# A first column block of 768 columns instead of a narrow last one, in a graph kernel of two layers

**Profile.** How to read it: one execution, slowest core, us unless ns; L and a number is a source line. 1 busy time by engine, 2 the same in 40 slices (tenths; PEclk the granted TensorE clock), 3 DMA queues, 4 the chain that set the end, 5 groups by cost and what they waited for, 6 DMA issues and landing times.

```text
span 650.4 us, 9649 instructions; the slowest of 8 cores (648.7 to 650.4 us)
## 1 busy us (share of the span) xinstructions
PE 642.5 (99%) x3592; PEld 334.0 (51%) x3592; DVE 467.2 (72%) x828; ACT 357.7 (55%) x769; POOL 100.6 (15%) x127
## 2 busy tenths in 40 slices
PE   8899999999999999999999999999999999999998
PEld 3344444444444444444445865555555555555556
DVE  5997697776865245655736888899999997798041
ACT  5886995664685542434251757566577565664010
POOL 3655253232355210000000000000000000000000
DMA  8997679999899520875553575002211000000001
GB/s 247 318 314 238 178 191 296 280 258 307 249 300 292 140 82 1 182 156 114 113 86 109 128 201 115 1 1 48 49 50 33 1 1 1 0 2 1 1 0 53
DMA packets 69711, 83.57 MB, mean 128 GB/s; under 512 B 30496, under 2 KB 37792, under 8 KB 69664
## 3 DMA queue, kind: packets, MB, share of 16 engines
q1 hardware_dynamic: 69664, 82.95, 47.0%
HBM read 75.27 MB, written 0.85 MB: 117 GB/s over the span
## 4 chain that ended last, share of the span: by engine, by line
PE 82%; ACT 5%; DVE 5%; DMA 4%; issue 2%; SPq 1%; POOL 0%; DVEq 0%; POOLq 0%
PE z_ps L1760 34%; PE z_ps L1560 32%; PE o_ps L1641 9%; PE o_ps L1864 4%; DMA m_reg<-adjT_in 4%; ACT junk L1310 3%; DVE bst L737 2%; PE z_ps L1864 1%; ACT s_reg L1295 1%; DVE h_reg L742 1%; DVE own_reg L761 1%; SPq L546 0%; PE c_ps L1656 0%; ACT h_reg L1299 0%; PE c_ps L1823 0%
## 5 line engine op out<-in xcount | busy, mean ns | idle before, releaser
L1760 PE MATMUL z_ps<-h_reg,x_reg 128*128 128x416 f16 x1248 | 221.7, 339 | 0.0
L1760 PEld LDWEIGHTS z_ps<-h_reg,x_reg 128*128 128x128 f16 x1248 | 121.3, 98 | 96.8 <-issue 1.2
L1560 PE MATMUL z_ps<-x_reg,h_reg 128*128 128x512 fp8e4 x592 | 131.0, 379 | 0.5 <-DVE m_reg L849 0.5
L1560 PE MATMUL z_ps<-m_reg,h_reg 128*128 128x512 fp8e4 (+1 forms) x528 | 95.1, 337 | 0.8 <-POOL h_reg L710 0.7
L1560 PEld LDWEIGHTS z_ps<-x_reg,h_reg 128*128 128x128 f16 x592 | 57.4, 98 | 69.0 <-issue 0.8
L1412 ACT ACTIVATE h_reg<-m_reg 128x832 f16<-128x832 f32 x52 | 46.6, 895 | 49.3 <-PE z_ps L1760 30.0
L1641 PE MATMUL o_ps<-m_reg 128*128 128x512 f16 x312 | 71.2, 379 | 0.0
L1403 ACT ACTIVATE m_reg<-o_ps,dot_junk 128x416 f32<-128x416 f32 x104 | 66.4, 689 | 6.4 <-PE o_ps L1683 3.4
L1560 PEld LDWEIGHTS z_ps<-m_reg,h_reg 128*128 128x128 f16 x528 | 50.1, 97 | 38.0 <-issue 1.7
L725 POOL TENSOR_TENSOR m_reg<-m_reg 128x416 f32<-128x416 f32 x4 | 5.2, 1288 | 361.4 <-DVE m_reg L1043 361.4
L1025 DVE TENSOR_TENSOR h_reg<-m_reg,h_reg 128x832 f16<-128x832 f32 x52 | 53.2, 1023 | 10.0 <-ACT h_reg L1412 9.2
(11 more groups left out here) (210 smaller groups left out, 775.6 us busy)
## 6 DMA issues: line engine op xcount, KB each, us to landing
m_reg<-adjT_in SPq DMA_DIRECT2D x48, 512.0 KB, 10.1
s_reg<-adjT_in SPq DMA_DIRECT2D x30, 512.0 KB, 9.8
s_reg<-W_in SPq DMA_DIRECT2D x36, 256.0 KB, 9.9
s_reg<-x_in SPq DMA_DIRECT2D x26, 256.0 KB, 5.4
x_reg<-x_in SPq DMA_DIRECT2D x12, 512.0 KB, 13.8
h_reg<-adjT_in SPq DMA_DIRECT2D x10, 416.0 KB, 5.6
x_reg<-a_in SPq DMA_DIRECT2D x4, 512.0 KB, 9.2
m_reg<-adjT_in SPq DMA_DIRECT2D x7, 256.0 KB, 4.5
```

Of the source, the lines that this page charges most:

```text
L1560: mm = nc.tensor.matmul(z_ps[:, k, 0:width(n)], h0[:, 2 * p + u, s, k * P:(k + 1) * P], a_buf(g)[:, u, 0:width(n)], start=p == 0 and u == ...
L1760: mm = nc.tensor.matmul(z_ps[:, k, 0:OWN], h1[:, 2 * p + u, hs, k * P:(k + 1) * P], hl_ring[:, q % HL_RING, ps, u], start=q in starts and ...
```

**Starting point.**

- median of 3 runs: 652.23 us (651.84 to 652.61)
- profiled execution: 652.24 us, span 650.4 us
- cores: 648.7 to 650.4 us
- PE busy: 642.5 us (99%), 3592 matmuls
- DVE busy: 467.2 us (72%)
- ACT busy: 357.7 us (55%)
- POOL busy: 100.6 us (15%)
- DMA: 83.57 MB, mean 128 GB/s
- HBM read: 75.27 MB

**Reference program.**

```python
# x (3327, 512) f32, adj (3327, 3327) 0/1, about 1% ones and the diagonal
def _L0_gnn_ref(input_features, adj, W, b):
    A = (adj != 0).astype(input_features.dtype)
    hidden = input_features @ W + b
    deg = jnp.sum(A, axis=0)
    return A @ hidden / deg[:, None]

def _L1_gnn_ref(h, adj_mat, W, a):            # 4 heads of 512
    ht = (h @ W).reshape(N, N_HEADS, N_HIDDEN).transpose(1, 0, 2)
    src = jnp.einsum('hnd,hd->hn', ht, a[:, :N_HIDDEN, 0])
    dst = jnp.einsum('hnd,hd->hn', ht, a[:, N_HIDDEN:, 0])
    e = jax.nn.leaky_relu(src[:, :, None] + dst[:, None, :], SLOPE) + adj_mat[None]
    att = jax.nn.softmax(e, axis=-1)
    return jnp.einsum('hij,hjd->hid', att, ht).mean(axis=0)

h = jnp.maximum(_layernorm(x), 0.0)
x = x + _L0_gnn_ref(h, adj, L0_gnn_W, L0_gnn_b)
h = jnp.maximum(_layernorm(x), 0.0)
x = x + _L1_gnn_ref(h, adj, L1_gnn_W, L1_gnn_a)
```

**Change tried.** Block 0 becomes 768 columns wide and five blocks of 512 follow, 78 steps of a pair instead of 91. The 256 extra columns of block 0 are summed in two banks of PSUM that the projection uses later, with 16 more matmuls of 256 columns per pair. Adjacency rows of block 0 are loaded 768 wide into three slots that lie over the five slots of the other blocks. The four tiles of the last block are projected after it and normalized as two groups of two. Head 0 begins with the maximum of 18 tiles. The spare buffers, load rates and the steps at which small work is placed are chosen anew. Transposes of the last 32 rows or columns become full ones of 128.

```diff
-NB = (NP + BW - 1) // BW
+EXTRA = 256
+NB = (NP - EXTRA) // BW
 IT = BW // P
-LASTW = NP - (NB - 1) * BW
+XT = EXTRA // P
 STEPS = NB * PAIRS
 OWN_BLK = 1
-OWN0 = OWN_BLK * BW
...
+WIDE_RING = 3
...
 OWN_MAX_TILE = 10
-SPARE_TILE = 12
-A_TILES = [16, 18, 8, 16]
+G_TILE = 6
+SPARE_TILES = [(14, 18), (22, 26), (18, 22)]
+A_LAST = PAIRS // 2
+A_TILES = [18, 20, 12, 18]
...
-GROUPS1 = [(4, 8), (0, 4), (8, 12), (12, 16), (16, 20), (20, 24), (24, 26)]
-SUM1_STEP = [56, 60, 65, 69, 72, 80]
+E_STEP = STEPS - PAIRS + 4
+GROUPS1 = [(6, 10), (0, 4), (4, 6), (10, 14), (14, 18), (18, 22), (22, 24), (24, 26)]
+SUM1_STEP = [48, 52, 56, 58, 62, E_STEP + 1]
 TILES1 = [t for t0, t1 in GROUPS1 for t in range(t0, t1)]
-DEG_STEP = 54
-RATES = [[1] * PAIRS, [1, 1, 2, 2, 3, 3, 2, 2, 1, 1, 1, 1, 1], [1, 2, 2, 2, 3, 3, 2, 2, 1, 1, 1, 1, 1],
-         [2, 3, 3, 3, 3, 3, 3, 2, 2, 2, 1, 1, 1], [3] * PAIRS]
+DEG_STEP = 47
+W1_SCALE_STEP = 50
+RATES = [[1] * PAIRS, [1, 1, 2, 2, 3, 3, 3, 2, 1, 1, 1, 1, 1], [2, 2, 2, 2, 3, 3, 2, 2, 2, 1, 1, 1, 1],
+         [3, 3, 3, 3, 4, 3, 3, 3, 3, 3, 3, 3, 3]]
 COUNTS = 4
 COUNT_LAG = 4
...
-RUN_PAIRS = 10
+RUN_PAIRS = 9
 RUN_TILES = 2 * RUN_PAIRS
...
+LATE_TURN = E_STEP + 3
...
+def start(n):
+    return n * BW + (EXTRA if n else 0)
...
-             (1, range(2 * IT), PAIRS, (SPARE_TILE // IT + 1) * PAIRS),
-             (2, range(2 * (NT - SPARE_TILE - 2 * IT)), PAIRS, ((SPARE_TILE + 2 * IT) // IT + 1) * PAIRS),
-             (3, range(A_MAIN), -1, STEPS - PAIRS),
-             (4, range(PAIRS), -1, STEPS)]
+             (1, range(2 * IT), PAIRS, (block_of(SPARE_TILES[0][0]) + 1) * PAIRS),
+             (2, range(2 * IT), PAIRS, STEPS),
+             (3, range(2 * IT), W1_END + 1, STEPS - PAIRS),
+             (4, range(A_MAIN), -1, STEPS - PAIRS),
...
+        wide = [m_reg[:, o1:o1 + 2 * (BW + EXTRA)], m_reg[:, o1 + 2 * (BW + EXTRA):o2]]
...
+        def zx_at(k):
+            return o_ps[:, k // 2, k % 2 * EXTRA:(k % 2 + 1) * EXTRA]
...
+                    sp.wait_ge(a_ready, PAIRS if g < PAIRS + ADJ_RING else g - ADJ_RING + 1)
+                    sp.dma_start(adj_slot(g), adj_t[:, 2 * p:2 * p + 2, start(n):start(n) + BW]
                                  ).then_inc(adj_in[g % ADJ_RING], 16)
+
+                def load_wide(p):
+                    if p >= WIDE_RING:
+                        sp.wait_ge(a_ready, p - WIDE_RING + 1)
+                    slot = wide[p % WIDE_RING]
+                    rows = adj_t[:, 2 * p:2 * p + 2]
+                    if p == 0:
+                        sp.dma_start(slot[:, :, 0:BW], rows[:, :, 0:BW]).then_inc(adj_first, 16)
+                        sp.dma_start(slot[:, :, BW:BW + EXTRA], rows[:, :, BW:BW + EXTRA]).then_inc(wide_in[0], 16)
+                    else:
+                        sp.dma_start(slot, rows[:, :, 0:BW + EXTRA]).then_inc(wide_in[p % WIDE_RING], 16)
 
...
-                load_x(1)
-                load_adj(0)
-                load_x(2)
-                load_adj(1)
-                load_x(3)
-                load_x(4)
-                load_adj(2)
-                for p in range(5, PAIRS):
+                for p in range(1, PAIRS):
                     load_x(p)
-                    load_adj(p - 2)
-                load_adj(PAIRS - 2)
-                load_adj(PAIRS - 1)
+                    load_wide(p - 1)
...
+                    if n == 0:
+                        slot = wide[p % WIDE_RING]
+                        if p == 0:
+                            dve.wait_ge(adj_first, 16)
+                        else:
+                            dve.wait_ge(wide_in[p % WIDE_RING], 16 * (p // WIDE_RING + 1))
+                        main = nc.vector.tensor_scalar(a_buf(g), slot[:, :, 0:BW], 0.0, AV,
+                                                       ALU.not_equal, ALU.mult, saturate=False)
+                        if p == 0:
+                            main.then_inc(a_first, 1)
+                            dve.wait_ge(wide_in[0], 16)
+                        nc.vector.tensor_scalar(a_extra[:, p], slot[:, :, BW:BW + EXTRA], 0.0, AV,
+                                                ALU.not_equal, ALU.mult, saturate=False).then_inc(a_ready, 1)
+                        return
...
+                    if n == 0:
+                        for k in range(KT):
+                            dve.wait_ge(gx_hi, k // 2 * 2 + 2)
+                            nc.vector.scalar_tensor_tensor(out=gx16[:, 1, k], in0=zx_at(k), scalar=GS / AV,
+                                                           in1=gx16[:, 0, k], op0=ALU.mult,
+                                                           op1=ALU.subtract).then_inc(gx_lo, 1)
...
-                c = len(GROUPS1) - 1
+                c = len(GROUPS1) - 2
                 for t in range(*GROUPS1[c]):
                     sum_late(t)
-                ln_variances(dve, *GROUPS1[c], NT + NT)
+                ln_variances(dve, *GROUPS1[c], NT + NT - 2)
                 less_max(5)
                 ln_scalars(dve, *GROUPS1[c], NG0 + c)
+                for t in range(*GROUPS1[c + 1]):
+                    sum_late(t)
+                ln_variances(dve, *GROUPS1[c + 1], NT + NT)
                 weigh(4)
+                ln_scalars(dve, *GROUPS1[c + 1], NG0 + c + 1)
                 for i in range(group_units(c), NT):
                     low1(i)
...
+                    if n > 0:
+                        return
+                    for u in range(2):
+                        act.wait_ge(a_act, done + u + 1)
+                        nc.scalar.activation(junk[:, u * BW:u * BW + EXTRA], a_extra[:, p, u], ACT.Copy, scale=1.0 / AV,
...
+                def extra_matmul(p, u, k, s):
+
+                    return nc.tensor.matmul(zx_at(k), h0[:, 2 * p + u, s, k * P:(k + 1) * P], a_extra[:, p, u],
+                                            start=p == 0 and u == 0 and s == 0 and k % 2 == 0,
+                                            stop=p == PAIRS - 1 and u == 1 and s == 1 and k % 2 == 1)
+
+                def extra_matmuls(p):
+
+                    for u in range(2):
+                        for k in range(KT):
+                            for s in range(2):
+                                mm = extra_matmul(p, u, k, s)
+                    return mm
+
                 def first_pair(p):
 
-                    pe.wait_ge(a_ready, p + 1)
+                    if p == 0:
+                        pe.wait_ge(a_first, 1)
+                    else:
+                        pe.wait_ge(a_ready, p + 1)
                     for u in range(2):
                         low0_done(pe, 2 * p + u)
                         for k in range(KT):
                             for s in range(2):
-                                mm = nc.tensor.matmul(z_ps[:, k, 0:BW], h0[:, 2 * p + u, s, k * P:(k + 1) * P],
-                                                      a_buf(p)[:, u, 0:BW], start=p == 0 and u == 0 and s == 0,
+                                mm = nc.tensor.matmul(z_ps[:, k], h0[:, 2 * p + u, s, k * P:(k + 1) * P],
+                                                      a_buf(p)[:, u], start=p == 0 and u == 0 and s == 0,
                                                       stop=False)
+                                if p > 0:
+                                    mm = extra_matmul(p, u, k, s)
+                    if p == 0:
+                        pe.wait_ge(a_ready, 1)
+                        mm = extra_matmuls(0)
                     mm.then_inc(a_pe, 1)
...
+                    extra_matmuls(PAIRS - 2)
...
+                    extra_matmuls(PAIRS - 1).then_inc(a_pe, 2)
...
-                        rows = P if t < OT - 1 else LAST_OWN
-                        mm = nc.tensor.transpose(bank[:, t * P:t * P + rows],
-                                                 columns[0:rows, t:t + 1].broadcast_to((rows, P)),
-                                                 ident[0:rows, 0:rows])
+                        mm = nc.tensor.transpose(bank[:, t * P:(t + 1) * P], columns[:, t:t + 1].broadcast_to((P, P)),
+                                                 ident[:])
...
-                    if n == NB - 1 and p == 1:
+                    if s == E_STEP:
...
-                        for i in range(NT - 2, NT):
-                            score(i)
-                    if (q, k) == (5, 0):
+                        score(NT - 4)
+                        score(NT - 3)
+                    if (q, k) == (4, KT - 1):
+                        score(NT - 2)
+                        score(NT - 1)
+                    if (q, k) == (5, 2):
```

More of the change, by code:

```diff
@@ L98 @@
 LATE_GROUP = 5
-LATE_TURN = 84
+LATE_TURN = E_STEP + 3
 FIRST_PAIRS = 4
@@ L108, with first_tile, block_of, counted_ops @@
 OUT_PARTS = [*((n, 0, OWN) for n in range(KT - 1)), (KT - 1, 0, OWN // 2), (KT - 1, OWN // 2, OWN)]
-def width(n):
-    return min(BW, NP - n * BW)
+def start(n):
+    return n * BW + (EXTRA if n else 0)
+def first_tile(n):
+    return start(n) // P
 def tiles_in(n):
-    return width(n) // P
```

(111 more changed lines are left out.)

85 lines of the change are left out of this document (44 added, 41 removed).

**Outcome.** New time over old: 1.0199, so slower.

| | before | after |
|---|---|---|
| median | 651.77 us | 665.29 us |
| ratio | | 1.0199, 95% interval 1.0186 to 1.0213 |
| profiled execution | 652.24 us | 665.54 us |
| spans of the 8 cores | 648.7 to 650.4 us | 658.7 to 663.8 us |
| mean granted clock | 1.000 on every core | 0.987 to 0.997 |

The account below looks back on a forecast made before the run. TensorE was taken to bound the kernel almost everywhere, except the first column block, where loads and conversions lost 3.7 us. The sum was 652.2 - 3.7 + 0.8 = 649.3 us, range 646.8 to 652.6.

Parts of the forecast that it names:

- the block lost 3.7 us to loads and conversions: First column block: 48.6 us for 208 matmuls that need 44.9 us; nearly all of the 3.7 us comes back.
- block 1's first loads: Behind block 0: loads of block 1 start only when the last wide slot is converted; part of about 0.8 us.
- 0.8 us for everything on the other side: After and behind block 0: four tiles projected last, normalization nearer head 0, block 1's later loads, ScalarE's counting; about 0.8 us.
- named as a risk: ScalarE's counting, filling 31.5 of 31.5 us after block 0, gets two short operations more per pair; part of about 0.8 us.
- two more tiles' work, about 5 us: Head 0: later tiles' VectorE work, about 5 us, falls where only 6 us are free, so pairs wait for low halves.
- the unlikely case: Head 0 and block 1: 5 us of new waits give 653.5 us; slower by over 0.2% had chance 0.14.
- The sum: Whole kernel: 652.2 - 3.7 + 0.8 = 649.3 us.
- Full transposes were taken as equal in cost: Transposes: the full ones replace eleven 32-row ones at nearly equal cost.

**Why the prediction was wrong.**

**The main cause.** The kernel became 13.0 us slower (651.77 to 664.80 us) because TensorE stands still at three places behind the first block, 4.7 us at 105, 2.1 us at 321 and 3.2 us at 434 us on the slowest core (and 1.4 us at 91 us ahead of the first), and runs at half clock for a while after each of the three. Moving only the 26 short degree counts of ScalarE from behind block 0 to steps 20 to 32 gave 656.3 us, 8.5 of the 13.0 us. That order in ScalarE's queue is the largest cause. With two more edits, the eviction of block 4 put ahead of one tile, and the row sums of pairs 4 to 8 of head 0 cut to 16 columns, the kernel took 651.6 us, ratio to before 1.0001 (0.9987 to 1.0016). That last edit leaves out a part of the softmax denominator, so the kernel measures the cost and is no replacement.

**Right: what bounds the first block, and what it wins.** The forecast said that the block lost 3.7 us to loads and conversions and that 768 columns would make TensorE its limit. It is busy 67.88 of 67.88 us there, for 44.9 + 22.9 us of matmuls, and it starts 0.5 us earlier. The 3.7 us were won.

**Right: block 1's first loads do no harm.** They were feared to come late. The only wait there is one of 0.7 us, and VectorE, which ends it, was working from 80.56 us on and waited for no load.

**Wrong, and decisive: 0.8 us for everything on the other side.** ScalarE had been read as busy 31.5 of 31.5 us behind block 0 and named as a risk, but the risk was priced by a guess and not by what stands behind that queue. The trace of the kernel before had the price: counting a pair took 1.23 us, two counts of 256 columns add 0.8 us, eight pairs lie between the neighbour counts going in and coming out, so 6.4 us are added. TensorE's first projections wait on what comes out. Measured: waits of 4.7 and 1.4 us, and with the clock 8.5 us by the run that moved the counts. A saturated engine beside the path is harmless only as long as nothing on the path is queued in it.

**Wrong: head 0.** The forecast saw two more tiles' work, about 5 us, landing where VectorE had 6 us free, and kept waits from it for the unlikely case. The wait came from a deadline instead. Rescaling begins after 18 tiles instead of 20, so TensorE has two pairs (8.5 us) instead of three (12.7 us) to work on while factors are passed around, which takes 10.6 to 11.1 us in both kernels. Cutting VectorE's sums ahead of it brought the rescaling to 9.0 us behind the spread of the factors and the wait from 3.2 to 1.0 us, and the time fell from 664.8 to 662.0 us. So 2.1 us of the wait is VectorE's work, and 1.0 us is the rest of the chain. Another wait of 1.6 us behind it, for a low half from VectorE, is of the kind that was feared. It shows only on the cores whose clock stays at 1.00, and no run tested what causes it.

**Missing altogether: the clock.** The sum had waits at their own length. Behind the waits of 4.7, 2.1 and 3.2 us matmuls ran at the 1.2 GHz level for 2.8, 1.7 and 2.9 us more than they need, over a third of the loss of 19.5 us on the slowest core. It is not a fixed price: in the same execution two of the eight cores kept the granted clock at 1.00 behind the wait of 3.2 us, and two kept it behind waits of 1.7 and 2.1 us where three others lost it. The 3.7 us lost in block 0 before the change were many short waits, none over 0.6 us in the list of waits of the core shown, and the clock stayed at 1.00. So the change gave up idle time that cost its own length once, and took on idle time that on the slowest core cost over half as much again (7.4 us behind waits of 12.1 us). In the Trainium skill, "TensorE: Matmul & The Clock Gate", the section "HAM oscillation — how this bites in real kernels" describes a kernel whose waits for DMA put TensorE back to the low clock, so that each next tile starts cold; the trace agrees, with 5.10 us for twelve matmuls behind the first wait against 2.59 us ahead of it. When idle matmuls filled that wait, the profiled execution kept 2.60 us, and a clock of 1.00 there on all eight cores, and took 661.1 us. The median stayed at 665.1 us, with one core at 663.3 to 663.5 us each time and no trace of such a core, so this last step is shown in a trace and not in the median.

**Mis-sized: the transposes.** Full transposes were taken as equal in cost to the 32-row ones that they replace. Four full ones go from start to start in 0.44 us, and three full with one of 32 rows took 0.60 us. Over eleven groups that is a gain of about 1.8 us.

**What to carry to other kernels.**

When work is moved to an earlier stage, list what each in-order engine has queued behind it there, and compute when the operation that releases TensorE comes out; a share of busy time doesn't tell this, positions in the queue do. Where a serial chain (here maxima, factors, rescaling) must hide behind TensorE's remaining work, compare the two lengths before taking a step of that work away. A long wait of TensorE can cost more than its own length, so price it with a stretch at half clock behind it (1.7 to 2.9 us on the slowest core here). Remember that the cores differ in this and the slowest counts. And before a cost is put down to the clock, look at a core that kept it: here a wait of 1.6 us stood where the low clock had been.

**What the runs showed of the hardware.**

- What followed a wait of TensorE, over all cores of the profiled executions of the six kernels with the wide first block: behind waits of 1.0 to 1.6 us the granted clock stayed at 1.00 every time. Behind waits of 1.7 to 2.1 us in front of block 5 it fell in 7 of 13 cases, behind the wait of 3.2 us in head 0 in 23 of 32, and behind the wait of 4.7 us in 24 of 24. So the same wait is followed by half pace on one core and not on another. In the changed kernel the mean clock is 0.987 to 0.997 in one execution, and the cores end 5.1 us apart instead of 1.7 us.
- Idle matmuls of one row, 18 of them in 4.08 us, cut the wait of 4.7 us to 0.6 to 0.7 us, and the clock stayed at 1.00 behind it on all eight cores of the profiled execution.
- A count over 256 columns with its accumulator read takes ScalarE 0.40 us from start to start, one over 512 columns 0.61 us.
- A transpose on 32 of 128 rows costs more than a full one here: 0.60 against 0.44 us from start to start for the group of four.
